# Four fused convolution layers on eight cores: the idle matmuls on TensorE behind the opening are taken out

**Profiler page.** How to read it: one execution, slowest core, us unless ns; L and a number is a source line. 1 busy time by engine, 2 the same in 40 slices (tenths; PEclk the granted TensorE clock), 3 DMA queues, 4 the chain that set the end, 5 groups by cost and what they waited for, 6 DMA issues and landing times.

```text
span 135.2 us, 3965 instructions; the slowest of 8 cores (134.2 to 135.2 us)
## 1 busy us (share of the span) xinstructions
PE 125.9 (93%) x1700; PEld 75.2 (56%) x1700; DVE 87.9 (65%) x215; ACT 71.1 (53%) x139; POOL 34.4 (25%) x52
## 2 busy tenths in 40 slices
PE   6989798999999999999999989999898999899980
PEld 4757786676544444444438855663386564355530
DVE  6499703267730465785857475968886964979951
ACT  4776640168765879784845072721404924786400
POOL 8867910000000000000002897000691005320000
PEclk9999999999999999999999999999999999999999
DMA  4897300008193000000000000000000000405001
GB/s 127 181 279 219 72 5 0 5 0 204 39 277 96 0 0 0 0 0 0 5 0 5 0 5 0 0 5 0 0 0 0 7 5 0 115 9 121 5 0 59
DMA packets 3841, 6.23 MB, mean 46 GB/s; under 512 B 752, under 2 KB 2608, under 8 KB 3824
## 3 DMA queue, kind: packets, MB, share of 16 engines
q1 hardware_dynamic: 3600, 5.58, 15.3%
q0 software_dynamic: 192, 0.40, 1.2%
q10 hardware_dynamic: 32, 0.01, 0.0%
HBM read 4.98 MB, written 0.20 MB: 38 GB/s over the span
## 4 chain that ended last, share of the span: by engine, by line
PE 85%; DVE 7%; ACT 3%; issue 2%; DVEq 0%
PE psum L817 26%; PE psum L1086 8%; PE psum L622 6%; PE psum L610 5%; PE psum L920 3%; PE psum L971 3%; PE psum L827 3%; PE psum L1042 3%; PE psum L752 2%; PE psum L1178 2%; PE psum L1131 2%; PE psum L953 2%; PE psum L1071 2%; PE psum L695 2%; PE psum L1094 2%; PE psum L1075 2%
## 5 line engine op out<-in xcount | busy, mean ns | idle before, releaser
L817 PE MATMUL psum<-keys_and_wv_then_pairs,w_w 128*64 128x392 f32 (+4 forms) x144 | 25.5, 506 | 0.3 <-ACT keys_and_wv_then_pairs L1786 0.2
L555 POOL TENSOR_SCALAR map_c<-keys_and_wv_then_pairs,vectors 32x392 f32<-32x392 f32 (+1 forms) x8 | 6.9, 860 | 56.7 <-DVE keys_and_wv_then_pairs L1410 56.1
L817 PEld LDWEIGHTS psum<-keys_and_wv_then_pairs,w_w 128*64 128x64 f32 x144 | 11.6, 135 | 13.9 <-issue 11.0
L622 PE MATMUL psum<-idle_zeros 128*128 128x256 bf16 x73 | 12.9, 299 | 1.0 <-DVE table_warmer L1243 1.0
L1086 PE MATMUL psum<-reached,act_tables 128*32 128x392 f16 (+2 forms) x288 | 12.8, 306 | 0.5 <-DVE reached L1552 0.4
L1086 PEld LDWEIGHTS psum<-reached,act_tables 128*32 128x32 f16 x288 | 6.5, 96 | 5.8 <-DVE reached L1552 2.3
L1399 DVE TENSOR_SCALAR keys_and_wv_then_pairs<-psum,vectors 64x392 f32<-64x392 f32 (+5 forms) x15 | 8.2, 548 | 2.3 <-PE psum L817 2.2
L817 PE MATMUL psum<-keys_and_wv_then_pairs,w_dw 128*64 128x280 f32 (+1 forms) x72 | 9.3, 397 | 0.0
L1786 ACT ACTIVATE keys_and_wv_then_pairs<-psum,vectors 64x392 f32<-64x392 f32 (+5 forms) x15 | 7.8, 517 | 2.9 <-PE psum L817 2.7
L622 PEld LDWEIGHTS psum<-idle_zeros 128*128 128x128 bf16 x73 | 6.7, 107 | 3.9 <-issue 1.8
L1419 DVE TENSOR_SCALAR keys_and_wv_then_pairs<-psum 64x392 f32<-64x392 f32 (+3 forms) x10 | 5.0, 500 | 3.4 <-PE psum L817 3.3
(11 more groups left out here) (217 smaller groups left out, 253.9 us busy)
## 6 DMA issues: line engine op xcount, KB each, us to landing
w_l<-pack_l SPq DMA_DIRECT2D x1, 768.0 KB, 4.9
w_dw<-pack_dw SPq DMA_DIRECT2D x2, 256.0 KB, 5.9
w_gate<-pack_gate SPq DMA_DIRECT2D x1, 464.0 KB, 7.9
x_parity<-xp SPq DMA_DIRECT2D x1, 392.0 KB, 4.9
near_products<-xq SPq DMA_DIRECT2D x1, 392.0 KB, 6.3
weighted<-argument SPq DMA_DIRECT2D x4, 98.0 KB, 2.9
weighted<-argument POOLq DMA_DIRECT2D x4, 98.0 KB, 2.9
w_w<-pack_w SPq DMA_DIRECT2D x2, 192.0 KB, 4.3
```

Of the source, the lines that this page charges most:

```text
L555: nc.gpsimd.tensor_scalar(inner(PC, r0, nr)[at:at + 32], src[:, first:first + nr, 1 + q:1 + q + SIDE - 1:2], V[lanes, VCOL["vb"]:VCOL["vb" ...
L622: nc.tensor.matmul(psum[:, bk, 0:IDLE], zeros[:, 0:128], zeros[:, :], start=True, stop=True)
L817: mm = nc.tensor.matmul(psum[MAIN[h], bk, 0:n * SIDE], w[:, x, h, :], maps[h][:, span(h, first, n, entries), x:x + SIDE], start=(x == 0 an ...
```

**Timings so far.**

| | before |
|---|---|
| median of 3 runs | 137.58 us (137.06 to 137.59) |
| profiled execution | 136.98 us, span of its slowest core 135.2 us |
| spans of the 8 cores | 134.2 to 135.2 us |
| TensorE (PE) busy | 125.9 us, 93% of the span |
| VectorE busy | 87.9 us, 65% |
| ScalarE busy | 71.1 us, 53% |
| idle matmuls (L622) | 73, 12.9 us busy, mean 299 ns |
| chain that ended last | PE 85%, DVE 7%, ACT 3%; L622 6% |

**Computes.**

```python
# x: (4, 32, 56, 56) float32
# layer 0: window attention (7x7 windows), gate, two depthwise/pointwise pairs
x = window_attention(x, wq, wk, wv, wo, go, bo) + x
t = softmax(conv(x, wt, pad=1), axis=1)
x = silu(bn(conv(t, wp), gp, bp, 0.001)) + x
for dw, ga, ba, pw, gb, bb in ((dw1, g1, b1, pw1, g2, b2), (dw2, g3, b3, pw2, g4, b4)):
    x = silu(bn(conv(x, dw, pad=1, groups=CH), ga, ba, 1e-05))
    x = silu(bn(conv(x, pw), gb, bb, 1e-05))
# layer 1: three steps
for _ in range(3):
    t = relu(conv(x, w1) + b1)
    x = x + (conv(t, w2) + b2) / 3
x = relu(x)
# layer 2: instance norm, mask, 3x3 neighbourhood attention
out = leaky((out1 - mean) * rsqrt(var + 1e-5)), with out1 = conv(x, conv1_w) + conv1_b
mask = sigmoid(conv(out, mask_w) + mask_b)
xm = out * mask
sims = [sum(q * k[:, :, i:i+H, j:j+W]) for i in range(3) for j in range(3)]   # q, k, v: 1x1 convs of xm
attn = softmax(sims)
x = x + (conv(out, conv2_w) + conv2_b) * mask + (1 - mask) * sum(attn[n] * v[n])
# layer 3: piecewise quadratic wsilu in float16 steps
h = conv1x1(depthwise3x3(wsilu(conv1x1(x, dc0)), dc2), dc3)
out = h + x
f1, f2 = split(wsilu(conv1x1(out, ffn0)))
y = (conv1x1(f1 + f2, ffn2) + out + x) * quant_step
```

**Change tried.** Every `idle(...)` call behind the opening is taken out, and with them the list `TURN_IDLE`. The helper, the two calls of the opening, the zero matmuls that clear the sum banks (L851) and the two C banks (`clear`) stay, and so does every wait.

```diff
-TURN_IDLE = [2, 2, 3, 2]
 IDLE = 256
...
             for k in range(GROUPS - 1):
                 keys(k)
-            idle(1, 7)
             scores(0)
...
                 if i < GROUPS:
-                    idle(TURN_IDLE[i], 3 if i == 0 else RAW_BANK)
                     turn_probs(i)
...
             wt = W["wt"].rearrange("p (o m) -> p o m", o=9)
-            idle(4, 0)
             pe.wait_ge(S["x1_ready"], 2)
...
-            idle(3, 0)
             pe.wait_ge(S["gt_raw"], 1)
...
-            idle(4, 0)
             pe.wait_ge(S["gt_step"], 4)
...
             mm.then_inc(S["gt_tr"], 1)
-            idle(3, 0)
             pe.wait_ge(S["gt_ev"], 1)
...
-            idle(8, 0)
             for bk in SUM_BANKS:
...
-            idle(5, 0)
             pe.wait_ge(S["mom"], 1)
...
-            idle(9, 0)
             pe.wait_ge(S["y_act"], 2)
...
-            idle(3, 3)
             for r in range(NBLKS):
                 if r == 0:
                     pe.wait_ge(S["near_raw"], 1)
...
-            idle(4, 6)
             pe.wait_ge(S["in_fixed"], 3 * 16)
             pe.wait_ge(S["nt_ev"], 1)
...
                     spread(m)
-                    if k == 0:
-                        idle(1, VALUE_BANKS[0])
                     if m == 5:
                         inverse_turned()
...
-            idle(3, A_BANK)
             for s in SET_ORDER:
                 if s < DVE_SETS:
                     pe.wait_ge(S["mask_set"], s + 1)
```

**Predicted.** TensorE was taken as the bound where the change acts, 93% busy and holding 85% of the chain of waits. 137.6 - 1.7 direct gain + 3.4 for one full clock loss = 139.3 us, range 135.6 to 143.5.

**After the run.** New time over old: 1.0171, so slower.

The changed kernel takes 139.77 us, median of 3 runs (139.73 to 139.82), where the kernel before took 137.58 us (137.06 to 137.59). The ratio is 1.0171, 95% interval 1.0142 to 1.020: slower by 2.19 us, and the medians differ by 1.6%. In what follows, a fall is a drop of one core's own granted clock for some microseconds; two executions of the experiments, of 150.09 us (a whole die at a lower clock) and of 139.16 us (1.6% above the fastest of its kernel), lie outside the ratios and the counts.

The account below looks back on a forecast made before the run.

Parts of the forecast that it names:

- The direct gain: Idle matmuls' own time on the path, counted only where the awaited data is already there: 1.7 us off in sum.
- the turning of the probabilities: In attention, three groups of 2, 3 and 2 idle matmuls, about 0.97 us together: 0.7 us counted as gain.
- the gate's transposes: Four idle matmuls before them end at 28.99 us, VectorE's product at 28.61: 0.35 us gain.
- the x pieces: The eight idle matmuls at 31.13 us hide mostly behind these pieces: 0.25 us of 0.98 gained.
- the rest: Near scores, spreads and first table: put at 0.4 us gain together.
- Near scores and spreads: Two of the places that, with the first table, were to give 0.4 us together.
- First table: One of the places that, with near scores and spreads, were to give 0.4 us together.
- The clock's term: Thin stretch from 76.3 to 78.9 us loses the clock; mask convolution behind it at half clock costs 3.4 us more.
- a second place: Start of attention, 12 to 14 us: the same clock loss can happen, part hidden behind VectorE; not counted in the sum.
- A second full loss: Another full clock loss, possible around the spreads or the start of attention: would bring about 142 us.
- The other side: Gaps, at most about 3 us each and none fully empty, never let the clock fall: 135.9 us; faster by over 0.5% 0.32.

**Why the prediction was right, and where its terms were off.**

**The outcome and its cause.** I forecast 139.3 us, slower, with a range of 135.6 to 143.5; the changed kernel took 139.77 us against 137.58. The main cause is the one forecast: without the idle matmuls TensorE's granted clock falls on some cores from 2.4 to the 1.2 GHz level (1.00 to 0.50 in the profile), for some microseconds behind three thin stretches, namely attention, the moments and the spreads. In the profiled execution of the changed kernel the three slowest cores fell twice each, at 16 and at 81 us, and span 138.0 us; in that of the kernel before the slowest spanned 135.2 us and none fell. With the 28 idle matmuls outside these stretches taken out and the 32 inside them kept, the kernel took 137.23 us against 137.35 and no core fell. With attention's ten kept but narrowed from 256 to 8 columns, it took 138.41 us against 137.29, and in eight of nine executions one or two cores had a mean clock of 0.971 to 0.973, as cores have that fall at 16 us.

The Trainium skill, page "TensorE: Matmul & The Clock Gate", section "A second HAM failure mode: psum-queue depth-cycling", describes a kernel in which TensorE idles briefly but often between groups of matmuls and so moves between the two levels. This case's trace agrees: the longest idle time of TensorE in front of a fall here is only 1.35 us.

**The direct gain was too large: 1.7 us forecast, 0.5 us found.** This is what the idle matmuls' own time on the path was to give back. I had taken 0.7 us at the turning of the probabilities, 0.35 at the gate's transposes, 0.25 at the x pieces and 0.4 at the rest.
- Turning: a core that keeps its clock begins the gate convolution at 21.51 instead of 21.88 us, 0.37 us earlier. The seven idle matmuls stood in TensorE's chain of work, but without them it waits 0.24 us for ScalarE's copy of the turned probabilities, where there had been no wait.
- Gate and x pieces: from the start of the gate convolution to the products with the gate it is 7.58 instead of 7.70 us, so 0.12 us; by the first convolution of layer 2 a core without a fall is 0.5 us ahead (70.7 instead of 71.2 us), as the two gains together say.
- Near scores and spreads: nothing (8.04 against 8.05 us from the first spread to layer 3 on a core whose clock held there).
- First table: its sums start 2.20 instead of 2.62 us after layer 3 does, and the next stage, the depthwise convolution, 5.68 instead of 5.67. The 0.4 us are won and given back within the table, which waits for its later masks.

**The clock's term: one full loss of 3.4 us forecast; one is smaller, but the slowest core has two.** I had let the whole mask convolution run at the low level. It took 4.92 instead of 3.41 us, since the clock came back 3.4 us after it fell, before the stage's end: 1.51 us. Attention, which I had named as a second place and expected to be partly hidden, costs most: 6.9 us at the low level, and the gate convolution 2.40 us later than on a core without the fall. The two together are 3.9 us; less 0.5 us of gain, the slowest cores stand 3.4 us behind at the depthwise convolution of layer 3 (112.3 instead of 108.9 us). The sum of the forecast, 3.4 less 1.7, is 1.7 us; it came near the measured 2.19 us partly by luck, since the gain was taken 1.2 us too large and the loss, one place instead of two, 0.5 us too small. A second full loss was to bring about 142 us; the slowest cores had two losses, but neither was a full one.

**From 3.4 us on a core to 2.2 us in the time.** The step that I had not made is that the time is that of the slowest of eight cores. Before the change the slowest is whichever core came late for other reasons: in the executions of the kernel before it spans from 134.9 to 135.9 us, where a core in the middle spans 134.9. In the three of the changed kernel it is a core with a mean clock of 0.963 or 0.969, at 137.9 or 138.0 us each time, so 2 to 3 us more. That the other delays and two falls rarely meet on one core would explain the lesser difference, but it was not tested. Part of the difference also lies in the store at the end: in the two profiled executions it took 2.1 us to landing on the slowest core before and 1.7 to 1.9 us on the three slowest cores after.

**The other side was real, for single cores.** I had given 0.32 to the clock not falling at all. One core of the 24 in the three executions of the changed kernel did keep 1.00 all through, and it spans 134.0 us. A chance of this kind per core becomes nearly none when all eight must have it. That may be why the three times lie within 0.09 us of each other; but when the changed kernel got attention's ten back, four executions spread over 1.5 us.

**What stays open.** Two cores with the same work at the same times up to 16 us part there, one to 1.2 GHz and one not. What TensorE did before does not tell them apart. The Trainium skill, page "TensorE: Matmul & The Clock Gate", section "What's actually happening", calls the monitor behind the gate free-running, so that a switch depends on where in its own cycle the work falls; that fits, but it was not tested here. One regularity in the traces speaks for it: on each of the three cores that fell at 16 and at 81 us, the second fall began 64.8 to 64.9 us after the first, and in the changed kernel with attention's ten put back it began 20.5 us after the first on both cores that fell at 79 and at 99 us. Why just these pairs of places fall together on one core was not tested either, and so it stays open why that kernel still took 139.69 us.

**What to carry to other kernels.**

Matmuls of zeros that seem only to fill waits are to be judged by the granted clock in the stage behind them, not by their share of the chain: here 60 of them cost about 0.5 us of path and held back falls that cost 1.1 to 2.4 us each on the core that they hit. Take them out place by place, and look at every core: with 28 of the 60 out, no core fell in nine executions, while taking out any one of the three groups that make up the other 32 let cores fall. A fall that hits a core only now and then still sets the time of an eight-core kernel, since the slowest core counts.

**What the runs showed of the hardware that had not been expected.**

- The clock fell although TensorE had not stood still for more than 1.35 us in front of the fall: it was busy 1.83 of the 3.00 us before the fall at 16 us (2.01 of 3.00 us before the change, with no fall), and it had been busy for 6.00 of the 7.00 us before the one at 97 us.
- Falls differ in length: 6.9 us at 0.50 behind attention, with TensorE busy for 6.00 of 6.00 us in its middle, and 3.4 to 3.5 us behind the moments and the spreads.
- Ten matmuls of 8 columns did not hold the clock at attention where ten of 256 columns did: cores fell in eight of nine executions, and in none of the kernel before (44 executions).
- The clock row of the page reads 1.00 in the opening as well, where ten zero matmuls of 256 columns take 2.31 us, 0.231 us each; the same matmuls take 0.98/8 = 0.12 us each later, at 31 us. The first is the pace of the 1.2 GHz level, the second that of 2.4: in the opening the durations tell, not the row.
